# Another order of the first query pair, the softmax sums and M, and one projection tile behind each key pair

**Profiler page.** The page is one execution under the profiler, slowest core; times in us unless marked ns, Lnnn a source line. Parts: engine busy times, 40 slices in busy tenths (PEclk is TensorE's granted clock), DMA queues, the critical chain, the costliest instruction groups (busy, mean ns, idle before and its releaser), DMA issues.

```text
span 2400.5 us, 41412 instructions
## 1 busy us (share of the span) xinstructions
PE 2194.6 (91%) x17264; PEld 1489.0 (62%) x17264; DVE 1690.3 (70%) x2728; ACT 1013.0 (42%) x1393; POOL 1134.8 (47%) x802
## 2 busy tenths in 40 slices
PE   4679999999999999999999989999999999999996
PEld 1455766657566665756666566675756666566664
DVE  5667767677686777768677776777668677776762
ACT  5345353443534444353453524435353443524430
POOL 0074472635537164462626437164562626437163
PEclk8799999999999999999999999999999999999997
DMA  9357374674747467283755738467384755737350
GB/s 290 101 106 167 71 175 95 168 135 106 158 97 176 97 144 172 65 182 89 176 123 117 157 92 180 96 151 158 74 175 92 182 112 132 147 98 169 62 132 36
DMA packets 695691, 315.50 MB, mean 131 GB/s; under 512 B 668880, under 2 KB 669264, under 8 KB 687184
## 3 DMA queue, kind: packets, MB, share of 16 engines
q1 hardware_dynamic: 695504, 312.86, 57.5%
HBM read 111.48 MB, written 33.55 MB: 60 GB/s over the span
## 4 chain that ended last, share of the span: by engine, by line
PE 49%; DVE 26%; DMA 7%; ACT 6%; POOL 6%; issue 4%; SPq 2%; POOLq 0%; DVEq 0%; ACTq 0%
PE ps L867 13%; PE ps L869 13%; PE ps L868 13%; DMA kq<-kx 7%; DVE kx L585 4%; PE ps L915 3%; PE ps L911 3%; DVE ke L724 3%; DVE qmx L720 3%; PE ps L912 3%; DVE opnd L585 3%; DVE qsum L730 3%; POOL kx L360 2%; POOL ke L355 2%; DVE stage L652 1%
## 5 line engine op out<-in xcount | busy, mean ns | idle before, releaser
L355 POOL TENSOR_TENSOR ke<-ke,qrcp 128x1024 f32<-128x1024 f32 x128 | 243.9, 1905 | 604.1 <-DVE qrcp L736 604.1
L867 PE MATMUL ps<-ct_m,kq 128*128 128x256 f16 x1024 | 289.4, 283 | 52.8 <-DVE ct_m L833 44.5
L867 PE MATMUL ps<-kq,ct_m 128*128 128x128 f16 (+1 forms) x1536 | 315.8, 239 | 15.2 <-ACT ke L440 15.2
L868 PE MATMUL ps<-kq,ct_m 128*128 128x128 f16 (+1 forms) x1536 | 315.4, 238 | 0.0
L869 PE MATMUL ps<-kq,ct_m 128*128 128x128 f16 (+1 forms) x1536 | 315.1, 238 | 0.0
L867 PE MATMUL ps<-xh,wb 128*128 128x256 f16 x1024 | 280.9, 274 | 12.4 <-DVE x2t L741 9.4
L461 ACT ACTIVATE ke<-ke 128x1024 f32<-128x1024 f32 x128 | 135.1, 1056 | 372.2 <-DVE ke L724 372.2
L868 PE MATMUL ps<-ct_m,kq 128*128 128x256 f16 x1024 | 289.3, 283 | 0.0
L869 PE MATMUL ps<-ct_m,kq 128*128 128x256 f16 x1024 | 288.7, 282 | 0.0
L360 POOL TENSOR_TENSOR kx<-ke,kx 128x1024 f16<-128x1024 f32 x128 | 279.4, 2183 | 19.5 <-ACT kx L474 19.4
L474 ACT ACTIVATE kx<-ke 128x1024 f16<-128x1024 f32 x128 | 135.2, 1056 | 361.5 <-DMA kq<-kx 244.4
(11 more groups left out here) (153 smaller groups left out, 5361.5 us busy)
## 6 DMA issues: line engine op xcount, KB each, us to landing
stage<-in_x SPq DMA_DIRECT2D x32, 1024.0 KB, 5.9
x2t<-in_xt SPq DMA_DIRECT2D x64, 512.0 KB, 4.7
out<-x2t SPq DMA_DIRECT2D x64, 512.0 KB, 5.2
stage<-in_ctx SPq DMA_DIRECT2D x30, 1024.0 KB, 6.6
wb<-in_aT SPq DMA_DIRECT2D x1, 4096.0 KB, 17.6
x2t<-in_bT SPq DMA_DIRECT2D x2, 2048.0 KB, 15.1
kq<-kx SPq DMA_TRANSPOSE x256, 4.4
stage<-in_ctx SPq DMA_DIRECT2D x3, 512.0 KB, 6.4
```

Of the source, the lines that this page charges most:

```text
L355: nc.gpsimd.tensor_tensor(e, e, r, ALU.mult).then_inc(q_nrm, 1)
L867: nc.tensor.matmul(acc, l_hi, r_hi, start=first, stop=False)
L868: nc.tensor.matmul(acc, l_hi, r_lo, start=False, stop=False)
```

**Timings so far.**

| | us |
|---|---|
| median of 3 runs | 2398.89 (2397.79 to 2400.26) |
| time of the profiled execution | 2402.34 |
| its span | 2400.5 |
| PE (TensorE matmul) busy | 2194.6 (91%) |
| DVE (VectorE) busy | 1690.3 (70%) |
| ACT (ScalarE) busy | 1013.0 (42%) |
| POOL (GpSimd) busy | 1134.8 (47%) |
| mean granted TensorE clock | 0.958 of full speed |

**Computes.**

```python
# _L0_xattn_ref(layernorm(x), ctx, ctx, ...): 256 channels, 2048 positions, 8 heads of 64
qh = softmax(Wq @ q, axis=-2) * SCALE      # over the 64 channels of a head
kh = softmax(Wk @ k, axis=-1)              # over the 2048 positions
vh = Wv @ v
context = einsum('bhdn,bhen->bhde', kh, vh)
out = Wo @ einsum('bhde,bhdn->bhen', context, qh) + bo
x = x + out / norm(out, axis=1) * g * sqrt(256)
# _L0_ffn_ref(layernorm(x), ...): 4096 tokens of 2048
probs = softmax(x @ gate_w.T); weights, sel = top_k(probs, 2); weights /= sum(weights)
x = x + sum_e w_full[:, e] * (x @ lora_A[e].T @ lora_B[e].T)
```

**Change tried.**

- TensorE: the second piece of the key-context product (heads 4 and 5) stands ahead of query pair 0, and the third between query pairs 0 and 1. Query pair 2 now goes to banks 2 and 3 (and so on in turn), so it waits for the key context to be copied out of them. Projection tiles 12 to 15 stand one behind each of key pairs 4 to 7, not all four behind the last.
- M: "values" stands ahead of the first y pair, the two "out_weights" one step earlier; the high half of M is one step earlier on ScalarE, its low half likewise on VectorE, where it stands behind a subtract.
- VectorE: in each step the sum of the pair before (q_total) stands ahead of the subtract of the new pair; the low half of the key context stands ahead of the subtract of pair 1.
- ScalarE: the copy of the key context stands ahead of the high half of pair 0 and the exponential of pair 1.

```diff
-Q_BANKS = [(0, 1), (0, 1), (0, 1), (2, 3), (0, 1), (2, 3), (0, 1), (2, 3)]
+Q_BANKS = [(0, 1), (0, 1), (2, 3), (0, 1), (2, 3), (0, 1), (2, 3), (0, 1)]
...
 # ScalarE
                     q_exponent(a, 0)
-                    q_exponent(a, 1)
-                    q_high(a, 0)
                     act.wait_ge(kc_ready, a.at(1, 1))
                     nc.scalar.activation(kc[:, HI, :, :], ps[:, KC_BANK:KC_BANK + 2, :], ACT.Copy,
                                          scale=1.0 / (S_K * S_C)).then_inc(kc_hi, 1)
+                    q_high(a, 0)
+                    q_exponent(a, 1)
...
-                    if s == 7:
+                    if s == 6:
                         act.wait_ge(m_read, a.at(4, 4))
                         nc.scalar.activation(mm[:, HI, :, :], mf, ACT.Copy).then_inc(m_hi, 1)
...
 # VectorE
                     q_subtract(a, 0)
                     q_total(a, 0)
-                    q_subtract(a, 1)
                     dve.wait_ge(kc_hi, a.at(1, 1))
                     low(kc[:, LO, :, :], ps[:, KC_BANK:KC_BANK + 2, :], 1.0 / (S_K * S_C),
                         kc[:, HI, :, :]).then_inc(kc_split, 1)
+                    q_subtract(a, 1)
...
-                    if a and s == 4:
+                    if a and s in (4, 5):
+                        m_rows(a, s - 4)
+                    if a:
+                        q_total(a, s - 1)
+                    if a and s == 3:
                         dve.wait_ge(bd_hi, a.at(1, 1))
                         nc.vector.tensor_tensor(bd[:, LO, :], bdf, bd[:, HI, :], ALU.subtract).then_inc(bd_split, 1)
-                    if a and s in (5, 6):
-                        m_rows(a, s - 5)
-                    if a and s == 7:
+                    if a and s < PAIRS:
+                        q_subtract(a, s)
+                    if a and s == 6:
                         dve.wait_ge(m_hi, a.at(1, 1))
                         nc.vector.tensor_tensor(mm[:, LO, :, :], mf, mm[:, HI, :, :], ALU.subtract).then_inc(m_split, 1)
-                    if a and s < PAIRS:
-                        q_subtract(a, s)
-                    if a:
-                        q_total(a, s - 1)
...
 # TensorE
-                elif s in (1, 2):
-                    pe.wait_ge(q_sub, a.at(8, s))
-                elif s == 3:
+                elif s == 1:
+                    pe.wait_ge(q_sub, a.at(8, 1))
+                elif s == 2:
                     pe.wait_ge(kc_split, a.at(1, 1))
...
                 elif p == 1:
-                    pe.wait_ge(q_sub, a.at(8, 7))
+                    pe.wait_ge(q_sub, a.at(8, 8))
...
-                    for p in range(4):
+                    for p in range(PAIRS):
                         k_pair(a, f, p)
                         h_tile(f, None, 8 + p)
-                    for p in range(4, PAIRS):
-                        k_pair(a, f, p)
-                    for i in range(12, NT):
-                        h_tile(f, None, i)
...
                     context(a, 0, 2)
+                    context(a, 2, 3)
                     q_pair(a, f, 0)
-                    context(a, 2, 3)
+                    context(a, 3, 4)
                     q_pair(a, f, 1)
-                    context(a, 3, 4)
...
+                    if a and s == 2:
+                        values(a)
                     if f:
                         y_pair(f, s - 2)
-                    if a and s == 2:
-                        values(a)
-                    if a and s in (4, 5):
-                        out_weights(a, s - 4)
+                    if a and s in (3, 4):
+                        out_weights(a, s - 3)
```

**Outcome.** The kernel now needs 4.8% less time.

The changed kernel takes 2284.1 us (median of 4 runs, 2283.15 to 2284.95), the kernel before 2398.94 us: a ratio of 0.9521 (95% interval 0.9505 to 0.9538), 114.8 us less. The profiled execution of the kernel before took 2402.34 us, so the spans differ by 117.7 us and not by 114.8.

The account below looks back on a forecast made before the run. The prediction took a path passing from engine to engine to bound the kernel's middle, though TensorE is busy 91% of the span. An output phase 5.3 us earlier in 15 turns gives 80 us, hence 2318 us, range 2285 to 2365.

Parts of the forecast that it names:

- filling the wait for the splits with a key-context piece: Before query pair 0: a 5.4 us piece of key-context products removes a 4.0 us wait and 2.5 us of slow matmuls.
- part is handed back at query pairs 1 and 2 and by VectorE: Forecast losses: second query pair waits about 1.3 us, third about 0.6 us, TensorE about 1 us for VectorE's steps.
- M's step removes the wait at output pair 0: Low half of M, waited for 2.8 us a turn, would be ready some 3 us before the first output pair.
- I put the output phase 5.3 us earlier a turn; 15 turns give 80 us: Forecast gain at the output phase: 5.3 us a turn, counted over 15 turns as 80 us.
- The way to slower, sums ahead of subtracts leaving VectorE idle for the exponential: VectorE idle about 1.1 us a step sets the pace; turn grows some 5 us, time 2470 us; slower had chance 0.08.
- spreading the projection tiles delays the key chain by about 0.9 us: At the key pairs: spreading four tiles delays the sixth by 1.4 us and, through ScalarE's order, the chain by about 0.9.

**Why the direction was right and the size too small.**

**The main cause.** The kernel became 114.8 us faster because two waits of TensorE went from every turn of about 143 us, and with each what hung on it. The first was 3.8 us for the low half of the normalised operand before query pair 0, with twelve matmuls at the low clock behind it (5.3 us in place of 2.8 us). The second was 2.8 us for the low half of M before output pair 0, behind which VectorE was also late for the next y pair. Putting the order, banks and copies around the first query pairs back made the changed kernel 58.6 us slower and brought the first wait back (4.7 us a turn); putting M one step later made it 53.1 us slower and brought the second back (3.5 us a turn).

**That filling the wait for the splits with a key-context piece removes it and the slow matmuls: right.** TensorE's waits for the splits fell from 82.4 to 18.4 us. Query pair 0 took 5.3 us at a granted clock of 0.50 before, and 2.8 us after.

**That part is handed back at query pairs 1 and 2 and by VectorE: right, with sizes near.** Forecast for query pairs 1 and 2 and for VectorE's steps were about 1.3, 0.6 and 1 us; the trace after shows 0.8 us at query pair 1, 0.3 us at query pair 2 and 1.5 us at y pair 5, besides 1.2 us at the first y pair. That this giving back decides was shown by a run of the kernel before with TensorE's order alone: new waits of 1.7 us at query pair 2 and 2.6 us at the first y pair, and a gain of 4.5 us in all.

**That M's step removes the wait at output pair 0, and that the output phase comes 5.3 us earlier: right.** M's low half was ready 3.3 us before output pair 0, which began 5.5 us earlier in a turn.

**The step that failed: "I put the output phase 5.3 us earlier a turn; 15 turns give 80 us".** The start of output pair 0 was taken as the end of the gain. But before, 4.5 us passed from there to y pair 6, and after 2.6 us, which is 1.9 us more; the turn as a whole gained 7.4 us. What filled the 4.5 us was VectorE. Held up until M's high half arrived, it did M's low half, a subtract and a sum before the update that y pair 6 needs, 5.8 us with the update. The late M was priced as a wait at output pair 0, and what it made late on VectorE at nothing. The low clock of output pair 0 (4.2 us in place of 2.8 us) is not the cause, for it was hidden behind VectorE: in two turns of before the pair ran at full clock, TensorE then waited 1.7 us at y pair 6 instead of 0.3 us, and 4.47 us passed all the same, as in each of the 15 turns in which both stand. The count was short as well: the first of the 16 turns gained 7.4 us too, and 16 times 7.4 is 118 us, the difference of the spans.

**The way to slower, sums ahead of subtracts leaving VectorE idle for the exponential: it did not happen as priced.** VectorE does wait for exponentials (1.1 us behind pair 0, where it did before, and 0.5 us behind two later ones). But with the subtract first again, and bd's low half kept early, it waited 0.4 to 0.9 us in each of four steps for TensorE's query pairs instead, and came to M's low half 1.7 us later. It made that up because M's low half then took 1.16 us in place of 2.90 us: an ordinary turn took the same 135.9 us and the kernel 2290.5 us. With bd's low half behind the subtract and the sum the kernel took 2327.4 us, since TensorE then waited 2.1 us for it at the output weights.

**That spreading the projection tiles delays the key chain by about 0.9 us: right, and it is a loss.** With tiles 12 to 15 behind the last key pair again the splits ended 1.1 us earlier, most turns took 1.1 us less and the changed kernel 2268.35 us, 15.8 us less. The likely reason is that VectorE's list behind the splits now sets the turn up to y pair 5: the wait there stayed at 1.5 us while everything came 1.1 us earlier.

Taken back one at a time, the group around the first query pairs was worth 58.6 us, M's earlier step 53.1 us, the sums ahead of the subtracts 6.4 us (with bd's low half kept early) and the spread of the projection tiles -15.8 us. That adds up to 102 us; 12 us of the 114.8 belong to their interplay, which no run here splits up.

**What to carry to other kernels.**

Follow a removed wait to the last point where the two timelines still differ, not to the instruction that waited: the engine that made it wait is late for its next duty as well (here 1.9 us a turn). Matmuls at the low clock behind a wait are not a cost of their own where the next instruction waits for another engine anyway: at output pair 0 of the kernel before they cost nothing, and 1.6 us a turn in the kernel with M one step later, where VectorE was not late. Before work is moved into a wait, ask what it used to cover in its old place: here bank reuse and a split operand were hidden by it, and the reorder alone gained 4.5 us on the kernel before, where the reorder with banks and copies fitted to it is worth 58.6 us in the changed kernel. Once the chain runs through one engine's list, a delay ahead of it costs in full, even if the engine that was delayed has time to spare.

**What the runs showed of the hardware.**

**M's low half on VectorE waits for a running GpSimd instruction.** M's low half, a tensor_tensor with both inputs in SBUF, took 1.22 us before, with GpSimd idle, and 2.90 us after, in each of 16 turns. VectorE's and GpSimd's timelines after (start us, us):

```profile
1362.99 2.90 DVE L837 TENSOR_TENSOR ct_m<-ct_m 128x1024 f16<-128x1024 f32 x1
```

```profile
1362.68 2.13 POOL L360 TENSOR_TENSOR kx<-ke,kx 128x1024 f16<-128x1024 f32 x1
```

GpSimd ended at 1364.81 and VectorE 1.08 us later. The low half of bd moved the other way. Before, it began 0.38 us behind a GpSimd instruction and took 2.07 us in 15 of 16 turns. After, it begins 0.16 us ahead of one and takes 0.63 us, while that one takes 2.22 us in place of 1.90 us. In the run with the low half of bd late, VectorE came first at M's low half, too, and GpSimd was the one to take longer, 2.75 us where it takes 1.90 us elsewhere. VectorE:

```profile
1391.15 1.16 DVE L837 TENSOR_TENSOR ct_m<-ct_m 128x1024 f16<-128x1024 f32 x1
```

GpSimd:

```profile
1391.31 2.75 POOL L355 TENSOR_TENSOR ke<-ke,qrcp 128x1024 f32<-128x1024 f32 x1 [1.22 <-DVE qrcp L736]
```

The Trainium skill, "SBUF — State Buffer" (SBUF: two separate sides), says that the two engines share one pair of ports under an exclusive lock, which whoever starts first holds for the whole instruction; of VectorE's instructions it names those with two SBUF inputs, against a GpSimd instruction that reads SBUF. The traces agree in both directions. M's low half stands right ahead of the update that y pair 5 waits 1.5 us for. With the subtracts ahead of the sums and bd's low half early it came first and took 1.16 us in 15 of 16 turns, but VectorE reached it 1.7 us later, and the turn stayed at 135.9 us. The changed kernel's own order without the collision was not tried.

**The low clock behind a wait is not certain.** In the kernel with M one step later, output pair 0 had the full clock in three turns and a lowered one in the others, behind equal waits of 3.5 us; in one turn of the kernel before, query pair 0 ran at full speed behind a wait of 3.8 us, and TensorE then waited 1.3 us at query pair 1 for VectorE instead, so that this turn took 142.3 us against 143.3 us. A low clock also stood behind a wait of 1.8 us, in the turn told next.

**A late transpose hit single turns.** In the turn of after that starts at 997.1 us, the transpose of the second high half of the keys was issued 25.6 us into the turn, at 1022.73, as in the ordinary turn, at 1296.25. ScalarE waited for it in both and went on 6.2 us behind the issue in the one and 4.5 us behind it in the other:

```profile
1028.95 1.91 ACT L456 ACTIVATE kx<-ke 128x2048 f16<-128x2048 f32 x1 [2.87 <-DMA kq<-kx]
```

```profile
1300.73 1.91 ACT L456 ACTIVATE kx<-ke 128x2048 f16<-128x2048 f32 x1 [1.12 <-DMA kq<-kx]
```

In the late turn the first key-context piece waited 1.8 us and, at a granted clock of 0.63 in its first 4.1 us, took 12.1 us in place of 10.6 us; the turn took 137.6 us in place of 135.9 us. Why that transpose took longer was not looked into.
